# Layer norm of finished node tiles inside the edge loop, TensorE's step reordered, u in the product's bank

### What does this kernel compute?

```python
ef = jnp.concatenate([x[source], x[target]], axis=1)
h = jax.nn.leaky_relu(layer_norm(ef @ w1 + b1, g1, be1), SLOPE)
h = jax.nn.leaky_relu(layer_norm(h @ w2 + b2, g2, be2), SLOPE)
h = h * edge_attr[:, None]
out = jax.ops.segment_sum(h, target, num_segments=N)
...
x = _layernorm(x + out, axis=-1)
```

### What does the change do?

In every round from the third on, ScalarE copies two finished node tiles out of acc (`held`), TensorE multiplies them by the centring matrix into a bank that held u before, VectorE takes statistics and reciprocals, and ScalarE writes the scaled rows and issues the store on its own queue. Each of these sits at a fixed step of the round (k = 2, 3, 4, 5, 6, 7). Three tiles are left for after the loop. u is written over the second product in its own bank, so the next product into that bank waits for y and not for u. In a TensorE step the source rows and picks now stand ahead of the second product. Rounds 0 to 2 are unrolled. The old final stage moves into the general path, taken when the targets don't fit the windows; a fourth test joins the choice between the paths.

```diff
         LAST = (G + 6) // K
+        LATE = 2 * (R - 1)
+        assert 0 < NN - LATE <= 4 and R > 4
+
+        def pair(r):
+
+            return not isinstance(r, int) or 2 <= r <= R
...
             ahead = range(-B, B)
-            step(0, {q: q + 1 for q in ahead}, {0: 1, -1: 0})
-            with eng.Fori(1, R) as r:
+            for r in range(3):
+                step(r, {q: r * B + q + 1 for q in ahead}, {0: r + 1, -1: r})
+            with eng.Fori(3, R) as r:
...
-        def act_low2():
-            return nc.scalar.activation(u_low[:], ps_u, ACT.Copy, scale=SLOPE)
+        def act_low2(bank):
+            return nc.scalar.activation(u_low[:], bank[:], ACT.Copy, scale=SLOPE)
...
         def dve_scale_shift2(bank, rstds):
             for t in range(T):
-                ins = nc.vector.scalar_tensor_tensor(ps_u[:, t, :], bank[:, t, :], rstds[:, t:t + 1], beta2_bc[:],
+                ins = nc.vector.scalar_tensor_tensor(bank[:, t, :], bank[:, t, :], rstds[:, t:t + 1], beta2_bc[:],
                                                      op0=ALU.mult, op1=ALU.add)
             return ins
 
-        def dve_leaky2(slot):
-            return nc.vector.tensor_tensor(y[:, slot, :, :], ps_u, u_low[:], ALU.max)
+        def dve_leaky2(slot, bank):
+            return nc.vector.tensor_tensor(y[:, slot, :, :], bank[:], u_low[:], ALU.max)
...
+            def fast():
+                rounds(sp, step)
+                full = NN - LATE if NL == P else NN - LATE - 1
+                sp.wait_ge(fin_ready, R)
+                sp.dma_start(out[LATE * P:(LATE + full) * P].rearrange("(t p) c -> p t c", p=P),
+                             fin3[:, 0:full, :]).then_inc(out_done[0], 16)
+                if NL < P:
+                    sp.dma_start(out[(NN - 1) * P:N], fin3[0:NL, full, :]).then_inc(out_done[0], 16)
+                sp.wait_ge(out_done[0], 16 * (1 + (NL < P)))
+
+            both_paths(sp, fast, general)
...
-                        act_low2().then_inc(low_ready[g5.place], 1)
+                        act_low2(ps_h[g5.buf]).then_inc(low_ready[g5.place], 1)
+                    if k == 2 and pair(r):
+
+                        act.wait_ge(acc_done, r * 2)
+                        if not isinstance(r, int) or r > 2:
+                            act.wait_ge(fT_ready, r - 2)
+                        nc.scalar.copy(held[:].rearrange("p j c -> p (j c)"),
+                                       acc[:, bass.ds(r * (2 * P) + (MARGIN - 4 * P), 2 * P)]).then_inc(node_held, 1)
+                    if k == 6 and pair(r):
+                        act.wait_ge(mvf_ready, r - 1)
+                        nc.scalar.activation(stdf[:, 0, 0:2], mvf[:, 0, 0:2, 1], ACT.Sqrt,
+                                             bias=eps_col[:, 0:1]).then_inc(stdf_ready, 1)
+                    if k == 7 and pair(r):
+                        act.wait_ge(rstdf_ready, r - 1)
+                        if not isinstance(r, int) or r > 2:
+                            act.wait_ge(out2_done, (r - 2) * 16)
+                        for j in range(2):
+                            ins = nc.scalar.activation(fin2[:, j, :], ps_f[:, j, :], ACT.Copy,
+                                                       scale=rstdf[:, 0, j:j + 1])
+                        ins.then_inc(fin_ready, 1)
+                        act.wait_ge(fin_ready, r - 1)
+                        act.dma_start(out[bass.ds(r * (2 * P) - 4 * P, 2 * P)].rearrange("(t p) c -> p t c", p=P),
+                                      fin2[:]).then_inc(out2_done, 16)
...
+            def fast():
+                rounds(act, step)
+                late = NN - LATE
+                act.wait_ge(mvf_ready, R)
+                nc.scalar.activation(stdf[:, 0, 0:late], mvf[:, 0, 0:late, 1], ACT.Sqrt,
+                                     bias=eps_col[:, 0:1]).then_inc(stdf_ready, 1)
+                act.wait_ge(rstdf_ready, R)
+                for j in range(late):
+                    ins = nc.scalar.activation(fin3[:, j, :], ps_l[:, j, :], ACT.Copy, scale=rstdf[:, 0, j:j + 1])
+                ins.then_inc(fin_ready, 1)
+                act.wait_ge(out2_done, 16 * (R - 1))
+
+            both_paths(act, fast, general)
...
-                    if live(r, k, 4):
-                        g = Back(counts, turns, k, 4)
-                        if live(r, k, 6):
-                            g6 = Back(counts, turns, k, 6)
-                            pe.wait_ge(u_ready[g6.place], g6.count)
-                        pe.wait_ge(z_ready[g.place], g.count)
-                        pe_second_product(g.buf, ps_h[g.buf]).then_inc(h_ready[g.place], 1)
...
                         mm.then_inc(c_ready[g.place], 1)
+                    if live(r, k, 4):
+                        g = Back(counts, turns, k, 4)
+                        if live(r, k, 6):
+                            g6 = Back(counts, turns, k, 6)
+                            pe.wait_ge(y_ready[g6.place], g6.count)
+                        pe.wait_ge(z_ready[g.place], g.count)
+                        pe_second_product(g.buf, ps_h[g.buf]).then_inc(h_ready[g.place], 1)
                     if live(r, k, 6):
 
                         g = Back(counts, turns, k, 6)
@@ -808,6 +867,22 @@
                                                   start=(g.place == 0 and t == 0), stop=True, skip_group_check=True)
                         if g.place == J - 1:
                             mm.then_inc(o_ready, 1)
+                    if k == 3 and pair(r):
+                        pe.wait_ge(node_held, r - 1)
+                        if not isinstance(r, int) or r > 2:
+                            pe.wait_ge(fin_ready, r - 2)
+                        for j in range(2):
+                            mm = nc.tensor.matmul(ps_f[:, j, :], held[:, j, :], less_mean[:], start=True, stop=True)
+                        mm.then_inc(fT_ready, 1)
+
+            def fast():
+                rounds(pe, step)
+                pe.wait_ge(acc_done, S + 1)
+                pe.wait_ge(fin_ready, R - 1)
+                for j in range(NN - LATE):
+                    at = MARGIN + (LATE + j) * P
+                    mm = nc.tensor.matmul(ps_l[:, j, :], acc[:, at:at + P], less_mean[:], start=True, stop=True)
+                mm.then_inc(fT_ready, 1)
...
+                nc.vector.tensor_scalar(miss[:, 3, :], dst_min[:], first_col[:, 0:1], 0.0, ALU.subtract, ALU.is_lt)
...
+                    if k == 5 and pair(r):
+                        dve.wait_ge(stf_ready, r - 1)
                     if norm2:
                         for t in range(T):
                             tile = bass.ds(r * (K * T) + (k - 5) * T + t, 1)
                             nc.vector.tensor_scalar(seg[:, g5.place, t, :], iota_ps,
                                                     dst_rel[:].rearrange("p s k t -> p (s k t)")[:, tile],
                                                     ew_all[:, tile], ALU.is_equal, ALU.mult)
+                    if k == 4 and pair(r):
+                        dve.wait_ge(fT_ready, r - 1)
+                        for j in range(2):
+                            ins = nc.vector.bn_stats(stf[:, 0, j, :], ps_f[:, j, :])
+                        ins.then_inc(stf_ready, 1)
+                    if k == 5 and pair(r):
+                        for j in range(2):
+                            ins = nc.vector.bn_aggr(mvf[:, 0, j, :], stf[:, 0, j, :])
+                        ins.then_inc(mvf_ready, 1)
+                    if k == 7 and pair(r):
+                        dve.wait_ge(stdf_ready, r - 1)
+                        nc.vector.reciprocal(rstdf[:, 0, 0:2], stdf[:, 0, 0:2]).then_inc(rstdf_ready, 1)
+                    if norm2:
                         dve.wait_ge(low_ready[g5.place], g5.count)
-                        dve_leaky2(g5.place).then_inc(y_ready[g5.place], 1)
+                        dve_leaky2(g5.place, ps_h[g5.buf]).then_inc(y_ready[g5.place], 1)
 
             def fast():
                 rounds(dve, step)
-                dve.wait_ge(acc_done, S + 1)
-                nc.vector.nop().then_inc(sums_done, 1)
+                late = NN - LATE
+                dve.wait_ge(fT_ready, R)
+                for j in range(late):
+                    ins = nc.vector.bn_stats(stf[:, 0, j, :], ps_l[:, j, :])
+                ins.then_inc(stf_ready, 1)
+                dve.wait_ge(stf_ready, R)
+                for j in range(late):
+                    ins = nc.vector.bn_aggr(mvf[:, 0, j, :], stf[:, 0, j, :])
+                ins.then_inc(mvf_ready, 1)
+                dve.wait_ge(stdf_ready, R)
+                nc.vector.reciprocal(rstdf[:, 0, 0:late], stdf[:, 0, 0:late]).then_inc(rstdf_ready, 1)
```

More of the change, by code:

```diff
@@ L133, in gnn_layer @@
         dst_max = sb("dst_max", [S, J], F32)
-        miss = sb("miss", [S, 3, J], F32)
+        miss = sb("miss", [S, 4, J], F32)
+        first_col = sb("first_col", [S, 1], F32)
         base_col = sb("base_col", [S, 1], F32)
@@ L171, in gnn_layer @@
```

(81 more changed lines are left out.)

### What did one profiled run look like?

One profiled execution on the slowest core, in us unless ns is written; L12 is line 12 of the kernel. 1 busy time (PEld: TensorE's weight loads), 2 busy tenths in 40 slices (PEclk: granted clock), 3 DMA queues, 4 the chain that ended last, 5 costly groups with the idle time before them and its releaser, 6 DMA issues.

```text
span 1077.2 us, 23264 instructions
## 1 busy us (share of the span) xinstructions
PE 822.9 (76%) x5574; PEld 656.8 (61%) x5674; DVE 933.7 (87%) x2819; ACT 758.4 (70%) x3843; POOL 747.9 (69%) x810
## 2 busy tenths in 40 slices
PE   4657788888887777777777778777777777777776
PEld 4545666666666566666666666656666566665565
DVE  3655999999999888988988988889899898898885
ACT  2435888778777777777777777777777777677665
POOL 2177777777777777777777777777777777777710
PEclk9777999999999999999999999999999999999998
DMA  7665333333333233333323333323333333332204
GB/s 189 184 203 131 88 91 87 89 87 90 87 88 87 80 85 90 81 85 88 86 81 86 90 78 87 88 79 87 88 81 85 89 86 80 86 90 78 55 11 120
DMA packets 96611, 100.10 MB, mean 93 GB/s; under 512 B 43470, under 2 KB 71627, under 8 KB 96536
## 3 DMA queue, kind: packets, MB, share of 16 engines
q0 software_dynamic: 25120, 51.50, 18.9%
q1 hardware_dynamic: 71392, 47.92, 15.9%
q10 hardware_dynamic: 72, 0.40, 0.2%
HBM read 88.12 MB, written 11.63 MB: 93 GB/s over the span
## 4 chain that ended last, share of the span: by engine, by line
POOL 68%; issue 22%; SPq 2%; PE 2%; DVE 2%; ACT 1%; DMA 1%; POOLq 0%; ACTq 0%; DVEq 0%
POOL a_src L518 68%; SPq L392 1%; SPq L402 1%; DMA src_table<-tab_src 1%; ACT junk L324 1%; DVE ps_t L364 0%; ACT x_all L680 0%; PE ps_c L843 0%; DMA out<-x_all 0%; PE ps_h L714 0%; DMA a_src<-src_table,src_idx 0%; DVE seg L1034 0%; PE ps_c L714 0%; DVE stf L1089 0%; SPq L394 0%
## 5 line engine op out<-in xcount | busy, mean ns | idle before, releaser
L518 POOL DMA_INDIRECT a_src<-src_table,src_idx x782 | 741.0, 948 | 278.5 <-issue 278.5
L324 ACT ACTIVATE junk<-ps_c 128x128 bf16<-128x128 f32 x784 | 206.4, 278 | 236.1 <-PE ps_c L795 233.4
L341 PE MATMUL ps_c<-a_src,ident 128*128 128x512 f32 x392 | 215.2, 631 | 119.6 <-DMA a_src<-src_table,src_idx 112.3
L364 DVE SCALAR_TENSOR_TENSOR ps_t<-ps_h,rstd,beta_bc 128x128 f32<-128x128 f32 x784 | 221.0, 350 | 0.1
L1034 DVE TENSOR_SCALAR seg<-ps_t,dst_rel,ew_all 128x64 f32<-128x64 f32 x784 | 214.3, 337 | 0.0
L351 PEld LDWEIGHTS ps_h<-mid,z 128*128 128x128 f32 x1568 | 208.4, 194 | 7.6
L351 PE MATMUL ps_h<-mid,z 128*128 128x128 f32 x1568 | 208.9, 277 | 5.1
L324 ACT ACTIVATE junk<-ps_h 128x128 bf16<-128x128 f32 x784 | 211.6, 317 | 0.0
L807 PE MATMUL ps_o<-seg,y 128*128 128x64 f32 x1568 | 208.2, 276 | 4.0 <-DVE y L369 4.0
L324 ACT ACTIVATION_READ_ACCUMULATOR junk<-ps_h 128x1 f32 x784 | 195.2, 250 | 0.0
L807 PEld LDWEIGHTS ps_o<-seg,y 128*128 128x128 f32 x1568 | 191.4, 192 | 4.4 <-DVE y L369 4.3
(11 more groups left out here) (143 smaller groups left out, 526.0 us busy)
## 6 DMA issues: line engine op xcount, KB each, us to landing
dst_bc<-dst_dram SPq DMA_DIRECT2D x98, 252.0 KB
a_src<-src_table,src_idx POOLq DMA_INDIRECT x782
win<-dst_table SPq DMA_DIRECT2D x196, 31.5 KB
dst_table<-tab_dst SPq DMA_DIRECT2D x12, 384.0 KB, 3.0
src_table<-tab_src SPq DMA_DIRECT2D x12, 256.0 KB, 3.3
out<-x_all SPq DMA_DIRECT2D x12, 256.0 KB, 2.3
x_all<-in_x SPq DMA_DIRECT2D x3, 768.0 KB, 11.2
x_all<-in_x SPq DMA_DIRECT2D x1, 512.0 KB, 8.6
```

The costliest lines, as they stand in the source:

```text
L324: ins = nc.scalar.activation(junk[:, which, junk_buf, t, :], bank[:, t, :], ACT.Square, accum_out=sums[:, t:t + 1])
L341: nc.tensor.matmul(bank[:], ident[:], a_src[:, slot, :, :], start=True, stop=True)
L364: ins = nc.vector.scalar_tensor_tensor(ps_u[:, t, :], bank[:, t, :], rstds[:, t:t + 1], beta2_bc[:], op0=ALU.mult, op1=ALU.add)
L518: nc.gpsimd.indirect_dma_start(out=dest, out_offset=None, in_=table, in_offset=bass.IndirectOffsetOnAxis(ap=index, axis=0)).then_inc(done, 16)
```

### What were the times without the change?

| what | value |
|---|---|
| time, median of 3 runs (range) | 1081.5 us (1081.3 to 1082.03) |
| profiled execution: time, span | 1079.05 us, 1077.2 us |
| busy TensorE, VectorE, ScalarE, GpSimd | 822.9, 933.7, 758.4, 747.9 us |
| GpSimd's gathers (line 518) | 782, 741.0 us busy |
| first, last gather issued | 47.98 us, 1026.06 us |
| last accumulation into acc | 1051.89 us |
| stores of the result | 1058.52 us to 1073.48 us |

### Faster or slower?

Change in run time: -1.3%.

The changed kernel takes 1067.18 us (1066.57 to 1068.21) against 1081.4 us (1080.03 to 1082.03): a ratio of 0.9872, 95% interval 0.986 to 0.9884, 14.2 us less.

What follows compares the result with a forecast made beforehand. The prediction took GpSimd's gathers to bound the loop, so the gain lay behind it: 1081.5 us, less 15 for the shorter final stage, plus 2.5 for the last pair in the drain, gave 1069 us, range 1064.5 to 1076.

Steps and rivals of the forecast that it cites:

- The gathers pace the loop, and the change leaves them alone: Edge loop: GpSimd sets the pace with indirect DMAs of 0.94 us, 0.30 us apart, 4.98 us for a step of four.
- The end shrinks by 15 us, to 10.5: Behind the loop: with one short batch left, the final stage shrinks from 25.3 us to about 10.5, 15 us less.
- The last pair costs 2.5 us in the drain: After the last gather: the last pair of node tiles falls into the drain and costs about 2.5 us there.
- The early backlog of some 20 us is worked off all the same: Early loop: the other engines' backlog, put at some 20 us, is worked off more slowly, but worked off.
- A round with backlog grows by 2.8 us, from 36.2 to 39.0, and so stays under the gathers: Loop, eight steps: about 0.9 us on VectorE and a 1.9 us ScalarE stall give 39.0 us, under GpSimd's 39.9.
- ScalarE's stall: Each round: ScalarE's two copies stand behind a reciprocal issued after seg, so the next sum of squares stalls 1.9 us.
- TensorE's new order counts as nothing, since the rows wait for the gather either way: TensorE's step in the loop: the new order was counted as 0 us, its rows waiting for the gather either way.
- Writing u in place may slow VectorE: Loop: the strongest way to slower, 5 us a round instead of 2.8, rounds of 41.2, end near 1113; slower 0.05.

### Why was the prediction right, and where two of its terms were not?

A round is eight steps of 512 edges, and the gathers for it take 40.0 us. y is what VectorE makes last in a step, and the lag is the time from the last gather of a group of 512 edges to the y of that group; the backlog is what the lag has above its settled value. The drain is what lies between the last gather and the last accumulation into acc.

The main cause of the 14.2 us is the end of the kernel. From the start of the last accumulation to the end of the span it took 25.3 us before and 8.95 us after, because 46 of 49 node tiles are normed and stored inside the loop, 44 of them while the gathers still run. With the new order and u in the product's bank, but the final stage left behind the loop, the kernel took 1080.89 us, 0.9992 of the time before (interval 0.9983 to 1.0002).

- *The gathers pace the loop, and the change leaves them alone.* Right. GpSimd issued 240 gathers in the 300 us from 500 on, 241 before. Moving the node tiles' reciprocal ahead of seg took 0.8 us out of the longest step of a round, and the kernel still took 1067.5 us: the added work hides under the gathers.
- *The end shrinks by 15 us, to 10.5.* Right in its mechanism, a little small: it shrank by 16.4 us. The guess kept some 6 us from accumulation to store, as with a batch of four (6.6 us before); the batch of three needs 4.7 us.
- *The last pair costs 2.5 us in the drain.* It was 1.4 us: from the last gather to the last accumulation 25.83 us before, 27.27 after. With the new order and no move it was 24.99 us, so by one profile of each the pair costs 2.3 us and the order gives 0.8 of them back.
- *The early backlog of some 20 us is worked off all the same.* Right. The lag behind the gathers started at 48.65 us before and settled at 25.8, a backlog of 22.9 us; it was gone at group 48 of 196 before and at about group 72 after.
- *A round with backlog grows by 2.8 us, from 36.2 to 39.0, and so stays under the gathers.* The sum was met, 38.1 and 39.0 us in the two rounds after the node work began, but by luck: two errors cancelled. Rounds without node work took 34.35 and 34.94 us with the new order, so the node work costs 3.2 to 4.7 us a round, not 2.8. The mis-sized term is ScalarE's stall, put at 1.9 us. From u_low's end to the next sum of squares it was 3.0 and 3.5 us in these two rounds: 1.7 and 1.8 us of waiting for the reciprocal behind seg, 0.63 us of copies, and 0.66 and 1.07 us in which ScalarE waits for its own copies and issues the store. The second of them in the timeline of the changed kernel:

```profile
212.33 0.60 ACT L352 ACTIVATE u_low<-ps_h 128x512 f32<-128x512 f32 x1
...
213.46 1.09 DVE L1112 TENSOR_SCALAR seg<-ps_t,dst_rel,ew_all 128x64 f32<-128x64 f32 x4
...
214.47 0.15 DVE L1126 RECIPROCAL rstdf<-stdf 128x2 f32<-128x2 f32 x1
...
214.74 0.63 ACT L688 ACTIVATE fin<-ps_t,rstdf 128x128 f32<-128x128 f32 x2 [1.82 <-DVE rstdf L1126]
...
215.54 0.42 ACTq L692 DMA_DIRECT2D out<-fin  x1
...
216.44 0.28 ACT L338 ACTIVATE junk<-ps_h 128x128 bf16<-128x128 f32 x1 [1.07 <-issue]
```

- *TensorE's new order counts as nothing, since the rows wait for the gather either way.* This step failed. The reason holds only once the backlog is gone: in the kernel before, TensorE waited for a gather with the rows 98 times from 300 to 800 us, 75.5 us in all, and not once from 95 to 250 us. In the backlog the new order takes some 2 us out of a round, and this paid for the part of the node work that the prediction missed. With the new order and u in the product's bank but no move, that brings no time, 1080.89 us. But the move needs a bank, so u is written over the product, and then the next product must wait for y. With the product back ahead of the rows and everything else as changed, the kernel took 1183.79 us: a chain from y over product, rows, picks, sum of squares and u_low to the next y closes, a round without node work takes 40.5 us and one with it 44.5, over the 40.0 of its gathers. GpSimd then waits for TensorE to free its buffers, 119.7 us in all, and the lag settles at 63 us instead of 26. The order is what makes the move possible. Whether the old order would have kept pace with u in a bank of its own is open; from 36.4 us a round before and 3.2 to 4.7 us of node work I estimate 39.6 to 41.1 us against the 40.0 of the gathers.
- *Writing u in place may slow VectorE.* It did not: the mean of one such instruction was 350 ns before and 347 ns after. What it brought is the later wait, for y, that the point above tells of.

### What carries over to other kernels?

If one engine paces a loop and the others have slack, a stage behind the loop whose inputs become final one after the other can move into it, and it costs nothing as long as a round with the added work stays under the pace, here 39 of 40 us. Ask of each freed buffer which wait it replaces by a later one, and put what now waits longest at the end of its engine's order: here the kernel with the wait for y in front of the rows took 117 us longer than with it behind them. A check of the new round against the pace also needs what the issuing engine spends on waiting for its own result and issuing the store, mostly 0.97 us here.

### What did the runs show of the hardware?

A one-hot pick on VectorE that starts just ahead of a gather can lengthen that gather. Timeline of the changed kernel:

```profile
1021.26 0.30 DVE L1092 TENSOR_SCALAR pick<-dst_bc,win_node 126x512 bf16<-126x512 int16 x1
1021.28 1.10 POOL L543 DMA_INDIRECT a_src<-src_table,src_idx  x1 [0.30 <-issue]
```

From 95 to 1030 us 26 of 746 gathers took over 1.02 us instead of 0.94 or 0.95, 10 before, and at each of them a pick had started 0 to 0.15 us earlier. Of the 47 picks that started in such a window 26 did this, 10 of 42 before. Together they lost some 3.5 us, 1.3 before, and the gathers took 2.4 us longer from first to last in the profiled pair. That the picks are the reason is not shown: the kernel with the reciprocal moved had 13 such gathers and took 980.56 us from first to last, the one with the new order and no move had 9 and took 980.18. The Trainium skill's page "SBUF — State Buffer", section "Who interferes with whom", says that VectorE in a two-port mode, which it says tensor_scalar can enter, and GpSimd exclude each other from a pair of ports, and that the one that issues first has the pair for its whole instruction while the other is blocked. The trace agrees in that it is the later one that loses, but the loss was at most 0.19 us (1.13 us, in the kernel before), less than the pick's 0.30, and many picks in the window cost nothing; whether these picks ran in a two-port mode no run here shows.
